# Second layer of a two-layer transformer: mask and maximum in one instruction, the FFN's rest in one block, the norms' VectorE work in another place

**Profile.** How to read it: one execution, slowest core, us unless ns; L and a number is a source line. 1 busy time by engine, 2 the same in 40 slices (tenths; PEclk the granted TensorE clock), 3 DMA queues, 4 the chain that set the end, 5 groups by cost and what they waited for, 6 DMA issues and landing times. The chain is left out here.

```text
span 2381.6 us, 37757 instructions
## 1 busy us (share of the span) xinstructions
PE 2220.0 (93%) x13400; PEld 1927.5 (81%) x13400; DVE 1926.3 (81%) x4233; ACT 1341.4 (56%) x3105; POOL 545.4 (23%) x516
## 2 busy tenths in 40 slices
PE   6899999879999999999999999999999999999996
PEld 4677776757778888889889888888988888898894
DVE  6888887868877989887987988798798888879763
ACT  3544433015636656775675677567567656756752
POOL 0212232420114223212211312222132132122210
PEclk9899999888999999999999999999999999999998
DMA  8001000416531112112111211211121121111100
GB/s 275 1 1 49 23 32 23 169 45 206 170 102 58 36 54 76 41 36 64 61 36 36 89 36 40 73 48 41 53 67 45 41 72 54 36 50 49 40 1 18
DMA packets 88537, 145.95 MB, mean 61 GB/s; under 512 B 8352, under 2 KB 55840, under 8 KB 88352
## 3 DMA queue, kind: packets, MB, share of 16 engines
q1 hardware_dynamic: 67104, 112.07, 14.6%
q0 software_dynamic: 6144, 16.79, 2.0%
q10 hardware_dynamic: 15104, 14.68, 1.8%
HBM read 105.76 MB, written 37.75 MB: 60 GB/s over the span
## 5 line engine op out<-in xcount | busy, mean ns | idle before, releaser
L871 ACT ACTIVATE pr<-bank,negmax 128x128 f32<-128x128 f32 (+3 forms) x512 | 265.9, 526 | 274.7 <-DVE negmax L1365 220.9
L562 POOL TENSOR_TENSOR wo_low<-wraw_o,wo_high 128x256 fp32r<-128x256 f32 x128 | 95.2, 744 | 921.0 <-ACT wo_high L607 921.0
L1365 DVE TENSOR_REDUCE negmax<-bank 128x1 f32<-128x128 f32 (+3 forms) x512 | 239.6, 489 | 13.1
L552 POOL TENSOR_TENSOR wqk_low<-wraw,wqk_high 128x512 fp32r<-128x512 f32 x128 | 165.1, 1290 | 335.8 <-ACT wqk_high L607 335.8
L977 DVE TENSOR_TENSOR p_low<-bank,p_high 128x512 fp32r<-128x512 f32 (+1 forms) x384 | 206.8, 593 | 9.1 <-ACT p_high L607 0.6
L1391 DVE SCALAR_TENSOR_TENSOR xs<-bank,rinv,xs 128x256 f32<-128x256 f32 x512 | 211.2, 475 | 1.2 <-PE bank L1506 1.2
L1504 PE MATMUL bank<-h_high,wqk_high 128*128 128x512 f32 x512 | 203.4, 397 | 2.2 <-DVE h_low L977 2.2
L1505 PE MATMUL bank<-h_low,wqk_high 128*128 128x512 f32 x512 | 203.4, 397 | 0.0
L1506 PE MATMUL bank<-h_high,wqk_low 128*128 128x512 f32 x512 | 203.3, 397 | 0.0
L1504 PE MATMUL bank<-wo_high,z_high 128*128 128x256 f32 x512 | 149.4, 292 | 52.9 <-issue 35.4
L607 ACT ACTIVATE p_high<-bank 128x512 fp32r<-128x512 f32 (+1 forms) x384 | 173.0, 529 | 0.7 <-PE bank L1808 0.7
(11 more groups left out here) (284 smaller groups left out, 6593.5 us busy)
## 6 DMA issues: line engine op xcount, KB each, us to landing
wraw<-in_wpair SPq DMA_DIRECT2D x64, 512.0 KB
wraw<-in_wpair SPq DMA_DIRECT2D x64, 256.0 KB
wraw_o<-in_wpair SPq DMA_DIRECT2D x64, 256.0 KB, 2.6
tokens_by_expert<-zero SPq DMA_DIRECT2D x10, 1024.0 KB, 10.4
xt<-tokens_by_expert SPq DMA_DIRECT2D x40, 256.0 KB, 3.2
expert_results<-ey ACTq DMA_DIRECT2D x40, 256.0 KB, 3.6
wres<-in_wexp SPq DMA_DIRECT2D x1, 6144.0 KB, 19.6
xs<-x_between_stages SPq DMA_DIRECT2D x8, 512.0 KB
```

The lines of the kernel that those rows point to most:

```text
L552: pool.tensor_tensor(low, wraw[r][:, 2 * e * D:2 * (e + 1) * D], high.bitcast(F32), ALU.subtract).then_inc(s_wq, 1)
L562: pool.tensor_tensor(wo2[e][1][:], wraw_o[r][:, e, :], wo2[e][0][:].bitcast(F32), ALU.subtract).then_inc(s_wo, 1)
L871: ins = sc.activation(pr[:, i, 0:(i + 1) * P], score(i), ACT.Exp, bias=negmax[:, i:i + 1], accum_out=rsum[:, i:i + 1])
L1365: ins = v.tensor_reduce(negmax[:, i:i + 1], score(i), AX_X, ALU.max, negate=True)
```

**Starting point.**

| | before |
|---|---|
| median of 3 runs (range) | 2369.8 us (2368.15 to 2373.53) |
| profiled execution: its own time, its span | 2383.38 us, 2381.6 us |
| mean granted TensorE clock | 0.973 |
| busy: PE, VectorE (DVE), ScalarE (ACT), GpSimd (POOL) | 2220.0 us (93%), 1926.3 us (81%), 1341.4 us (56%), 545.4 us (23%) |
| one batch of the second layer (1310.5 to 1512.0 us): PE, DVE busy, clock | 195.04 us, 167.85 us of 201.5 us, 1.00 |
| PE's waits in that batch that the profile lists | 6.4 us, all in front of `project_out` |
| PE's wait for the low part of the probabilities, 800 to 2300 us | 0.5 us, once |

**Computes.**

```python
def _L1_attn_ref(x, W_K, W_Q, W_V, W_O):
    k = jnp.einsum('ihd,bpd->biph', W_K, x)
    q = jnp.einsum('ihd,bpd->biph', W_Q, x)
    v = jnp.einsum('ihd,bpd->biph', W_V, x)
    scores = jnp.einsum('biph,biqh->biqp', k, q)
    mask = jnp.tril(jnp.ones((pos, pos), dtype=x.dtype))
    masked = scores * mask - jnp.float32(10000000000.0) * (1.0 - mask)
    attn = jax.nn.softmax(masked / jnp.sqrt(jnp.float32(d_head)), axis=-1)
    z = jnp.einsum('biqp,biph->biqh', attn, v)
    ...
    out = jnp.einsum('df,bqf->bqd', W_O, z_flat)

def _L1_ffn_ref(x, lut, gate_idx, up_idx, down_idx):
    gate = _ghost_linear(x, gate_idx, lut)      # x @ lut[gate_idx].T, 688 columns
    up = _ghost_linear(x, up_idx, lut)
    h = jax.nn.silu(gate) * up
    return _ghost_linear(h, down_idx, lut)

x = x + _L0_attn_ref(_layernorm(x), ...)
x = x + _L0_ffn_ref(_layernorm(x), ...)
x = x + _L1_attn_ref(_layernorm(x), ...)
x = x + _L1_ffn_ref(_layernorm(x), ...)
```

**Modification.** Three things. `score_max` masks and takes the maximum in one `tensor_tensor_reduce` for each score tile (negated sum and running minimum), against a mask of full width, in place of an addition on the diagonal block, a semaphore wait, and a `tensor_reduce`; the negated scores go through `Exp` with a scale of -1. The FFN's last unit has the remaining 48 gate columns in the lower 64 rows and the 48 up columns in the upper 64 rows of one product, where there were a gate and an up product of 128 columns each; the table of looked-up weights shrinks from 4608 to 4352 columns. In VectorE's `head`, the statistics, chains, applications and mixing stand after the output's addition and in front of the low parts of q and k; they stood behind v's low part. (A small buffer of the first layer also takes the place of another one.)

```diff
 INTER = 688
-INTER_PAD = -(-INTER // P) * P
-NM = INTER_PAD // P
+NFULL = INTER // P
+REST = INTER - NFULL * P
+NM = NFULL + 1
 LUTN = 16
-FW = KD * INTER_PAD * 2 + NM * D
+FW = KD * (2 * NFULL + 1) * P + NM * D
 LC = FW // NB
 
...
-        causal = sb("causal", [P, 2 * P], BF16)
+        causal = sb("causal", [P, NT * P], BF16)
...
         def ffn_weights(part):
             w = fw2[part]
-            return (w[:, 0:KD * INTER_PAD].rearrange("p (k n) -> p k n", k=KD),
-                    w[:, KD * INTER_PAD:2 * KD * INTER_PAD].rearrange("p (k n) -> p k n", k=KD),
-                    w[:, 2 * KD * INTER_PAD:].rearrange("p (m n) -> p m n", m=NM))
+            at = [0, KD * NFULL * P, 2 * KD * NFULL * P, KD * (2 * NFULL + 1) * P, FW]
+            views = [w[:, a:b] for a, b in zip(at, at[1:])]
+            return [view.rearrange("p (k n) -> p k n", k=KD) for view in views[:3]] + [
+                views[3].rearrange("p (m n) -> p m n", m=NM)]
 
...
-            pool.affine_select(out=causal[:], in_=causal[:], compare_op=ALU.is_ge, fill=NEG, base=0,
-                               pattern=[[0, 2], [-1, P]], channel_multiplier=1).then_inc(s_made2, 1)
+            pool.affine_select(out=causal[:], in_=causal[:], compare_op=ALU.is_ge, fill=NEG, base=(NT - 1) * P,
+                               pattern=[[-1, NT * P]], channel_multiplier=1).then_inc(s_made2, 1)
...
                     for i in tiles:
-                        ins = sc.activation(pr[:, i, 0:(i + 1) * P], score(i), ACT.Exp, bias=negmax[:, i:i + 1],
+                        ins = sc.activation(pr[:, i, 0:(i + 1) * P], score(i), ACT.Exp, scale=-1.0, bias=negmax[:, i:i + 1],
                                             accum_out=rsum[:, i:i + 1])
...
                 sc.wait_ge(s_fg, b * NM + m + 1)
                 if b * NM + m >= 2:
                     sc.wait_ge(s_fm, b * NM + m - 1)
-                sc.activation(fsg[m % 2][:], bank[6][:], ACT.Silu).then_inc(s_fs, 1)
+                used = slice(0, P if m < NFULL else P // 2)
+                sc.activation(fsg[m % 2][used, :], bank[6][used, :], ACT.Silu).then_inc(s_fs, 1)
 
             def high_unit(b, m):
                 sc.wait_ge(s_fm, b * NM + m + 1)
                 if m == 0 and b >= 1:
                     sc.wait_ge(s_fd, 2 * b)
-                high(fa2[0][:, m, :], ft[m % 2][:], s_fh)
+                used = slice(0, P if m < NFULL else P // 2)
+                high(fa2[0][used, m, :], ft[m % 2][used, :], s_fh)
...
             def score_max(g):
                 for n, tiles in enumerate(SCORE_BANKS):
                     v.wait_ge(s_s, 3 * g + n + 1)
-                    diagonal = DIAGONALS[n]
-                    v.tensor_tensor(diagonal, diagonal, causal[:, 0:diagonal.shape[-1]], ALU.add).then_inc(s_msk, 1)
-                    v.wait_ge(s_msk, 3 * g + n + 1)
                     for i in tiles:
-                        ins = v.tensor_reduce(negmax[:, i:i + 1], score(i), AX_X, ALU.max, negate=True)
+                        ins = v.tensor_tensor_reduce(score(i), score(i), causal[:, (NT - 1 - i) * P:NT * P], -1.0,
+                                                     -NEG, ALU.add, ALU.min, negmax[:, i:i + 1])
                     ins.then_inc(s_mx, 1)
 
...
             def ffn_product(b, m):
                 v.wait_ge(s_fs, b * NM + m + 1)
-                v.wait_ge(s_fu, b * NM + m + 1)
+                if m < NFULL:
+                    v.wait_ge(s_fu, b * NFULL + m + 1)
                 if b * NM + m >= 2:
                     v.wait_ge(s_fa, b * NM + m - 1)
-                v.tensor_tensor(ft[m % 2][:], fsg[m % 2][:], bank[7][:], ALU.mult).then_inc(s_fm, 1)
+                if m < NFULL:
+                    v.tensor_tensor(ft[m % 2][:], fsg[m % 2][:], bank[7][:], ALU.mult).then_inc(s_fm, 1)
+                else:
+                    v.tensor_tensor(ft[m % 2][0:P // 2, :], fsg[m % 2][0:P // 2, :], bank[6][P // 2:P, :],
+                                    ALU.mult).then_inc(s_fm, 1)
 
             def ffn_low(b, m):
                 v.wait_ge(s_fh, b * NM + m + 1)
-                low(fa2, ft[m % 2][:], s_fa, lambda part: part[:, m, :])
+                used = slice(0, P if m < NFULL else P // 2)
+                if b == 0 and m == NFULL:
+                    for part in fa2:
+                        v.memset(part[P // 2:P, m, :].bitcast(F32), 0.0)
+                low(fa2, ft[m % 2][used, :], s_fa, lambda part: part[used, m, :])
 
             def ffn_add(b, n):
                 v.wait_ge(s_fd, 2 * b + n + 1)
                 score_max(g)
                 if g > 0:
                     add_out(g - 1)
+                if b > 0:
+                    if h == H_STATS3:
+                        norm_stats(3, b - 1)
+                    if 0 <= h - H_CHAIN3 < 4:
+                        norm_chain(3, b - 1, h - H_CHAIN3)
+                    if h == H_APPLY3:
+                        norm_apply(3, b - 1)
+                if b + 1 < NB:
+                    if 0 <= h - H_MIX < 2:
+                        mix(b + 1, h - H_MIX)
+                    if h == H_STATS2:
+                        norm_stats(2, b + 1)
+                    if 0 <= h - H_CHAIN2 < 4:
+                        norm_chain(2, b + 1, h - H_CHAIN2)
+                    if h == H_APPLY2:
+                        norm_apply(2, b + 1)
                 if g + 1 < NG:
                     low_qk(g + 1)
                 if b > 0 and H_UNIT < h <= H_UNIT + NM:
                 if g + 2 < NG:
                     low_v(g + 2, bank[5][:])
                 if b > 0:
-                    if h == H_STATS3:
-                        norm_stats(3, b - 1)
-                    if 0 <= h - H_CHAIN3 < 4:
-                        norm_chain(3, b - 1, h - H_CHAIN3)
-                    if h == H_APPLY3:
-                        norm_apply(3, b - 1)
                     if h == H_TURN3:
                         layer_norm_low(3, b - 1, f2, 6)
                     if 0 <= h - H_UNIT < NM:
                         ffn_product(b - 1, h - H_UNIT)
                     if 0 <= h - H_DOWN < 2:
                         ffn_add(b - 1, h - H_DOWN)
-                if b + 1 < NB:
-                    if 0 <= h - H_MIX < 2:
-                        mix(b + 1, h - H_MIX)
-                    if h == H_STATS2:
-                        norm_stats(2, b + 1)
-                    if 0 <= h - H_CHAIN2 < 4:
-                        norm_chain(2, b + 1, h - H_CHAIN2)
-                    if h == H_APPLY2:
-                        norm_apply(2, b + 1)
-                    if h == H_TURN2:
-                        layer_norm_low(2, b + 1, h2[(b + 1) % 2], 6)
+                if b + 1 < NB and h == H_TURN2:
+                    layer_norm_low(2, b + 1, h2[(b + 1) % 2], 6)
                 low_z(g)
 
...
-            gate, up, down = zip(ffn_weights(0), ffn_weights(1))
+            gate, up, rest, down = zip(ffn_weights(0), ffn_weights(1))
 
             def ffn_unit(b, m):
                 if b == 0 and m == 0:
                     pe.wait_ge(s_fw, FFN_PARTS)
                 if m == 0:
                     pe.wait_ge(s_hTv[3], (b + 1) * KD)
+                if m == NFULL:
+                    project3(bank[6][:], lambda part, k: rest[part][:, k, :], f2).then_inc(s_fg, 1)
+                    return
                 project3(bank[6][:], lambda part, k: gate[part][:, k, m * P:(m + 1) * P], f2).then_inc(s_fg, 1)
                 project3(bank[7][:], lambda part, k: up[part][:, k, m * P:(m + 1) * P], f2).then_inc(s_fu, 1)
...
-    def padded(idx):
-
-        return np.concatenate([idx, np.full((INTER_PAD - INTER, D), LUTN, idx.dtype)])
-
-    fidx = np.concatenate([kt(padded(gi).T).reshape(P, -1), kt(padded(ui).T).reshape(P, -1),
-                           padded(di.T).reshape(NM, P, D).transpose(1, 0, 2).reshape(P, -1)], 1)
+    def padded(idx, n):
+
+        return np.concatenate([idx, np.full((n - len(idx), D), LUTN, idx.dtype)])
+
+    full = slice(0, NFULL * P)
+    rest = np.concatenate([padded(idx[NFULL * P:], P // 2) for idx in (gi, ui)])
+    fidx = np.concatenate([kt(gi[full].T).reshape(P, -1), kt(ui[full].T).reshape(P, -1), kt(rest.T).reshape(P, -1),
+                           padded(di.T, NM * P).reshape(NM, P, D).transpose(1, 0, 2).reshape(P, -1)], 1)
...
```

More of the change, by code:

```diff
@@ L162, in two_layer_program @@
             zero = sa("zero", [P, D])
-            before32 = sa("before32", [P, P])
             before = sa("before", [P, P], BF16)
@@ L172, in two_layer_program @@
                 sa(name, [P, UT, NEXP]) for name in ("aff", "bia", "r1", "r2", "pick", "place", "lower"))
+            before32 = rexp[:, 0:4, :].rearrange("p a n -> p (a n)")
             picks = sa("picks", [P, UT, NEXP], BF16)
@@ L183, in two_layer_program @@
         with ExitStack() as unpacked:
-            fws = unpacked.enter_context(nc.sbuf_tensor("fws", [P, FW], F32))
+            fws = unpacked.enter_context(nc.sbuf_tensor("fws", [P, FW + KD * P], F32))
```

(4 more changed lines are left out.)

**Predicted.** The prediction took TensorE to bound the second layer, with stops before the output projection. It summed 2369.8 - 40 (stops) - 10 (merged rest) - 2 (tail and table) = 2318 us, between 2302 and 2345.

**Effect.** The edit saved 3.2% of the run time.

The changed kernel takes 2293.58 us (2291.29 to 2298.77) against 2371.66 us of the kernel before, measured beside it: the ratio is 0.9675, with a 95% interval of 0.9662 to 0.9688, so 78 us less.

What follows compares the result with a forecast made beforehand.

Steps and rivals of the forecast that it cites:

- about 40: Second layer, before the output projection: moving the norms' work ahead of q's low part wins back about 40 of 52.9 us.
- the discount of a quarter: Low part of the probabilities, almost no slack: mixing and application may give some back, so about 40 of 52.9 us.
- off the path by itself: VectorE in the heads: its saving by itself is off the path; no separate term in the sum.
- the moved work meets time that the merged mask frees: Ahead of q's low part: the moved work meets time freed by dropping the mask's additions, 1.0 us a head.
- the maximum's pace: VectorE's masking and maximum: the merged instruction was expected to take about what the maximum took.
- The rival of the forecast: Merged instruction several times slower, VectorE limits every head, 0.8 us more in each of 128, about 2420 us; slower 0.07.
- the sum's 10 us: FFN's last unit: 6 of 12 products dropped, 0.23 us apart, 1.4 us times 7 batches, 10 us.
- TensorE is the limit: Second layer: a plain head's matmuls follow without a gap; the stop that adds up precedes the output projection, 52.9 us.
- The tail and the table: Last batch's tail: about 1 us from the merged rest; early on: perhaps 1 us from the shorter table.

**Why the prediction was right in direction and too small.**

**The main cause, and the step that failed.** The kernel takes 2293.58 us, where the forecast was 2318 us with a range of 2302 to 2345. The forecast read the cause rightly: TensorE's stops in front of the output projection came from the norms' work on VectorE. The step that failed is the size of that term: it expected "about 40" us from ending the stops, and counted nothing for the merged instruction. The move and the merged instruction together gave 70 us.

VectorE's tiny norm operations stood behind v's low part, at the time when GpSimd splits the next heads' weights in operations of 1.3 us. While GpSimd's operation ran, an operation on 128x4 elements that takes 0.16 us took 1.26 us, and the low part of z, which the output projection on TensorE waits for, came behind it. Two runs show it from both sides: the move alone made the kernel 55 us faster (2372.06 to 2317.02 us, stops in front of the output projection 52.9 to 1.5 us), and GpSimd's splits cut to 8 columns, which leaves most of the low parts of the q, k and v weights out, with the norms' work left in its old place, made it 52 us faster (2320.05 us, stops 9.0 us). VectorE's groups of two such operations between 800 and 2200 us (mean ns behind the comma) read before

```profile
L964 DVE TENSOR_TENSOR rt<-ry 128x4 f32<-128x4 f32 x42 | 31.9, 760 | 0.5
...
L960 DVE TENSOR_SCALAR ry<-va 128x4 int32<-128x4 int32 x14 | 17.7, 1262 | 0.0
```

and after

```profile
L968 DVE TENSOR_TENSOR rt<-ry 128x4 f32<-128x4 f32 x42 | 6.5, 154 | 0.5
...
L964 DVE TENSOR_SCALAR ry<-va 128x4 int32<-128x4 int32 x14 | 2.2, 157 | 0.0
```

With the move alone they took 154 and 158 ns, with GpSimd's splits short 169 and 184 ns. The Trainium skill has this as a rule (SBUF — State Buffer, section "Who interferes with whom"): "A DVE instruction with two SBUF inputs contends with a GpSimd instruction that reads SBUF". The trace agrees for the 128x4 operations with two such inputs (0.16 and 1.26 us). By the same section an instruction with at most one SBUF input, outside the modes that take both ports, does not contend; the trace agrees for the low part of z, with one input in PSUM, which took 0.69 us at 1311.93 in the kernel before, beside a GpSimd split of 1.30 us that began at 1311.81. The slow operation with a single input (1262 ns) is a `tensor_scalar`, which the same section lists among those that can take both ports.

**The stops: the mechanism was right, the size was not.** The forecast took about 40 of the 52.9 us of listed stops as the gain, because the moved work might delay the low part of the probabilities. The move and the merged instruction together gave 70 us (2373.38 us of before to 2303.86 us, beside each other). Two things were mis-sized. First, the discount of a quarter was not due for the whole change: 51.4 us of the listed stops went, and the wait for the low part of the probabilities is 2.1 us after and 1.4 us before. Second, a stop costs more than the idle time that the profile lists. PE's timeline in the kernel before, at such a stop:

```profile
1333.77 0.39 PE L1505 MATMUL bank<-k_low,q_high 128*128 128x512 f32 x1
1334.00 0.40 PE L1506 MATMUL bank<-k_high,q_low 128*128 128x512 f32 x1
1335.77 0.36 PE L1504 MATMUL bank<-wo_high,z_high 128*128 128x256 f32 x1 [1.37 <-issue]
```

Matmuls of 512 columns start 0.23 us apart, and the next one could have started at about 1334.24; it started at 1335.77, 1.53 us later, where the row lists 1.37 us. The last matmul counts as busy for 0.40 us, so a short stop shows little or not at all: in the same batch two more output projections started late, at 1346.72 by 0.27 us and at 1437.50 by 0.18 us, and their rows list no wait. In a batch this is visible as PE's busy time, 198.03 us before and 196.45 us with the same matmuls after the move and the merging: 1.6 us of "busy" a batch that no matmul needed; over eight batches that would be 13 us, an estimate. With the 51.4 us that makes 64 of the 70 us; where the other 6 us come from is not shown, and the comparison is uncertain by some 4 us.

**The merged instruction: "off the path by itself" was right, and left out what it does with the move.** Alone it gave 3 us (ratio 0.9988). With the move alone, TensorE waited 12.4 us for the low part of the probabilities, because the moved work now stood in front of it; the merged instruction's 0.97 us a head (2.72 to 1.75 us) took that wait away (1.4 us with both), and the kernel fell from 2317.0 to 2303.9 us. So it pays for the place that the move takes, 13 us. The forecast had this as a remark (the moved work meets time that the merged mask frees) and gave it no term of its own. That it runs at the maximum's pace held: 1.75 us for the four of a head, where the maximum alone had 489 ns four times, 1.96 us. The rival of the forecast, a slow merged instruction that would end at about 2420 us, did not come.

**The packed rest: 10 us was right only in company.** The FFN's last unit has six matmuls less in each batch, 0.23 us each, and the forecast counted them as a gain in any case, since TensorE was held to be the limit. With the rest alone the kernel was not faster (2373.66 against 2372.06 us, ratio 1.0016): the head of that unit ended on VectorE, which waited for ScalarE's `Silu` there and then had the norm's work in front of z's low part, and the stops rose from 52.9 to 61.5 us. With the move it gave 2 us (2314.97 against 2317.02 us; 4 us by the ratios to before), and the wait for the low part of the probabilities grew from 12.4 to 15.1 us. Only with both other parts did it give its 10 us (2303.86 to 2293.58 us, 8 us by the ratios to before; in a batch, 196.45 to 195.14 us). So the sum's 10 us came true, but the reason given for it, that TensorE is the limit, held in plain heads of the kernel before and not in the head where this work was removed; it holds there only once the other two parts have ended that head's waits, a condition that the forecast did not give.

**The tail and the table.** The forecast counted 1 us for each. The list of experts came at 524.2 to 525.0 us with the long table (without the slower execution of before) and at 520.3 to 523.2 us with the short one, so 1 to 5 us may be the table's; single executions do not settle it. In the tail the last unit's product on VectorE followed the one before after 3.06 us instead of 3.86 us, and the profiled execution lost more than that to the clock (below). No trace shows a gain in the tail: from the last store but one to the end it took 54.4 us in both other traces with the packed rest and 54.0 to 54.9 us in the five without it.

The sum from the runs, by medians: 55 us for the move, 13 us for the merged instruction after it, 10 us for the rest after both, 78 us in all. These are steps along one chain of kernels, so that they add up to the whole is no test. The last two compare kernels by runs of different groups, and by the intervals of their ratios each is uncertain by some 5 us.

**What to carry to other kernels.**

Before a matmul is taken out of a stage that TensorE bounds on average, look at which engine ends the very head that it stands in; a saving there becomes a wait as long as another engine arrives later. When one operation has two durations in a trace (0.16 and 1.26 us here), lay the other engines' timelines beside the long ones: moving it to a time when the other engine rests can be worth more than taking other work from its engine (55 us here against 3 us for the merged instruction alone). And a stop of TensorE costs its listed idle time and the tail of the last matmul that counts as busy (1.53 us here where 1.37 us were listed).

**What the runs showed of the hardware that was not expected.**

VectorE and GpSimd hold each other up in both directions: beside the norm's application, GpSimd's split of 0.74 us took 0.96 us in one batch, and the application of 1.38 us took 1.90 us in another, though in both the application, four operations in a row, had started 1.0 us before the split. What decided it is not shown.

In the tail of the profiled execution of after, TensorE's matmuls of 256 columns started 0.21 us apart after a stop of 2.87 us, and 0.12 us apart from 2287.38 on, as they do at the full level elsewhere:

```profile
2281.34 0.55 PE L1516 MATMUL bank<-fw_high,fa_high 128*128 128x256 f32 x1 [2.87 <-DVE fa_low L981]
...
2285.96 0.41 PE L1516 MATMUL bank<-fw_high,fa_high 128*128 128x256 f32 x1
2286.17 0.41 PE L1517 MATMUL bank<-fw_low,fa_high 128*128 128x256 f32 x1
...
2287.38 0.28 PE L1517 MATMUL bank<-fw_low,fa_high 128*128 128x256 f32 x1
2287.50 0.28 PE L1518 MATMUL bank<-fw_high,fa_low 128*128 128x256 f32 x1
```

The granted clock over this tail was 0.83, against 0.90 in the tail of before, so part of it ran at the lower of the two levels (1.2 and 2.4 GHz); the 27 matmuls at the wider spacing cost about 27 x 0.09 = 2.5 us, more than the rest had saved there.
